# The affine step of a feed forward's normalisation, made by ScalarE instead of VectorE

### Which function is being tuned?

```python
h = shift_token(x)
mu = h.mean(-1, keepdims=True)
var = h.var(-1, keepdims=True)
h = (h - mu) / jnp.sqrt(var + 1e-05) * lg + lb
h = h @ w1 + b1                       # 128 -> 2 x 341
a, g = jnp.split(h, 2, axis=-1)
h = a * jax.nn.gelu(g, approximate=False)
x = x + h @ w2 + b2                   # 341 -> 128
```

### What was edited?

ScalarE makes scale and shift as an Identity activation, twice from the same input: once in full (`fh`) and once written as fp32r (`fh_hi`). VectorE keeps the product with the inverse deviation (`xn`) and the lower half (`fh_lo`). `xn` and `fh` get two buffers. For tile t+1 ScalarE issues its two instructions between the first and the second Gelu of tile t, and VectorE the lower half before the third gated product of tile t.

```diff
-        xn = m.sb("xn", [P, TILE])
-        fh = m.sb("fh", [P, TILE])
+        xn = m.sb("xn", [P, 2, TILE])
+        fh = m.sb("fh", [P, 2, TILE])
...
+                def affine(t):
+                    act.wait_ge(xn_done, t + 1)
+                    if t >= 2:
+                        act.wait_ge(flo_done, t - 1)
+                        act.wait_ge(up_mm, 3 * t - 3)
+                    for dst, done in ((fh[:, t % 2, :], fh_done), (fh_hi[:, t % 2, :].bitcast(F32R), fhi_done)):
+                        nc.scalar.activation(dst, xn[:, t % 2, :], ACT.Identity, scale=W["ln"][:, 0:1], bias=W["ln"][:, 1:2]
+                                             ).then_inc(done, 1)
...
                 inverse_deviation(0)
                 inverse_deviation(1)
+                affine(0)
                 square(2)
                 for t in range(NT):
                     for r in range(3):
                         u = 3 * t + r
+                        if r == 1 and t + 1 < NT:
+                            affine(t + 1)
                         act.wait_ge(up_mm, u + 1)
...
                 def normalise(t):
                     dve.wait_ge(rstd_done, t + 1)
-                    if t >= 1:
-                        dve.wait_ge(fh_done, t)
-                    nc.vector.tensor_tensor(xn[:, :], p_c[:, t % 2, :], rstd[:, t % 2, :], ALU.mult).then_inc(xn_done, 1)
-                    dve.wait_ge(xn_done, t + 1)
-                    if t >= 1:
-                        dve.wait_ge(flo_done, t)
-                    nc.vector.tensor_scalar(fh[:, :], xn[:, :], W["ln"][:, 0:1], W["ln"][:, 1:2],
-                                            ALU.mult, ALU.add).then_inc(fh_done, 1)
+                    if t >= 2:
+                        dve.wait_ge(fhi_done, t - 1)
+                    nc.vector.tensor_tensor(xn[:, t % 2, :], p_c[:, t % 2, :], rstd[:, t % 2, :], ALU.mult).then_inc(xn_done, 1)
+
+                def rest(t):
                     dve.wait_ge(fh_done, t + 1)
-                    if t >= 2:
-                        dve.wait_ge(up_mm, 3 * t - 3)
-                    upper(nc.vector, fh_hi[:, t % 2, :], fh[:, :]).then_inc(fhi_done, 1)
                     dve.wait_ge(fhi_done, t + 1)
-                    lower(nc.vector, fh_lo[:, t % 2, :], fh[:, :], fh_hi[:, t % 2, :]).then_inc(flo_done, 1)
+                    lower(nc.vector, fh_lo[:, t % 2, :], fh[:, t % 2, :], fh_hi[:, t % 2, :]).then_inc(flo_done, 1)
...
                 normalise(0)
                 normalise(1)
+                rest(0)
                 for t in range(NT):
                     for r in range(3):
+                        if r == 2 and t + 1 < NT:
+                            rest(t + 1)
                         gated(t, r)
```

### What does the profiler show before the change?

One profiled execution on the slowest core, in us unless ns is written; L12 is line 12 of the kernel. 1 busy time (PEld: TensorE's weight loads), 2 busy tenths in 40 slices (PEclk: granted clock), 3 DMA queues, 4 the chain that ended last, 5 costly groups with the idle time before them and its releaser, 6 DMA issues. The chain is left out here.

```text
span 2309.2 us, 41607 instructions
## 1 busy us (share of the span) xinstructions
PE 2001.2 (87%) x14076; PEld 1258.2 (54%) x14076; DVE 1693.7 (73%) x4335; ACT 1307.8 (57%) x2668; POOL 979.0 (42%) x879
## 2 busy tenths in 40 slices
PE   6958888876999999749999977989898799899886
PEld 3313333325777777337777735656565566556554
DVE  3639999965888888548888946686676866766766
ACT  4944344443666665314445445775777566857765
POOL 0349899823000000434445424454353544544534
PEclk9979999986999999869999998999999989999998
DMA  1023333212112110362220011101000011011000
GB/s 64 4 77 109 109 110 109 73 74 76 37 37 74 37 37 0 140 201 49 56 56 27 19 69 44 36 2 35 17 20 29 1 45 35 2 35 36 2 1 37
DMA packets 43761, 116.69 MB, mean 51 GB/s; under 512 B 4648, under 2 KB 13632, under 8 KB 41088
## 3 DMA queue, kind: packets, MB, share of 16 engines
q1 hardware_dynamic: 43552, 114.06, 16.3%
HBM read 82.71 MB, written 16.12 MB: 43 GB/s over the span
## 5 line engine op out<-in xcount | busy, mean ns | idle before, releaser
L517 POOL TENSOR_TENSOR ms_inp<-a_w,ms_Bb 128x1024 f32<-128x1024 f32 x128 | 296.0, 2344 | 30.4 <-DVE ms_st L545 19.6
L545 DVE TENSOR_TENSOR_SCAN ms_st<-ms_ring,ms_inp 128x1024 f32<-128x1024 f32 x128 | 286.6, 2279 | 21.1 <-POOL ms_inp L517 11.4
L581 PE MATMUL ms_p_y<-ms_st,k_consts 128*128 128x512 f32 x512 | 252.8, 619 | 52.3 <-DVE ms_st L545 52.3
L1732 ACT ACTIVATE at_sqq<-at_sqk,at_nb,at_rnq 128x128 f32<-128x128 f32 x512 | 247.6, 486 | 16.8 <-DVE at_nb L1839 14.9
L809 ACT ACTIVATE mo_hid<-mo_p_up,b_gw 128x512 f32<-128x512 f32 x256 | 170.0, 694 | 130.9 <-PE mo_p_up L93 130.4
L1798 DVE SCALAR_TENSOR_TENSOR at_oT<-at_bank,d_dv,d_tables 128x512 f32<-128x512 f32 x256 | 180.9, 747 | 82.4 <-ACT at_sqq L1692 43.3
L502 ACT ACTIVATE ms_ring<-a_delta 128x1024 f32<-128x1024 f32 x128 | 131.8, 1030 | 187.5 <-DVE ms_st L545 176.8
L1920 POOL TENSOR_TENSOR at_sqq<-at_sqq,at_rs 128x256 f32<-128x256 f32 x256 | 162.2, 648 | 154.1 <-DVE at_rs L1847 152.0
L1293 ACT ACTIVATE ba_pT<-ba_p_t 128x512 f32<-128x512 f32 x240 | 133.3, 597 | 163.5 <-PE ba_p_t L1177 161.6
L1144 POOL TENSOR_SCALAR_AFFINE_SELECT ba_pT<-ba_pT 128x512 f32<-128x512 f32 x224 | 138.4, 635 | 170.7 <-ACT ba_pT L1293 169.4
L581 PEld LDWEIGHTS ms_p_y<-ms_st,k_consts 128*128 128x128 f32 x512 | 89.0, 191 | 214.9 <-DVE ms_st L545 144.3
(11 more groups left out here) (259 smaller groups left out, 5125.3 us busy)
## 6 DMA issues: line engine op xcount, KB each, us to landing
ms_Bb<-B_scratch SPq DMA_DIRECT2D x16, 2048.0 KB
mo_wb<-w_scratch SPq DMA_DIRECT2D x8, 2048.0 KB
at_v_mid<-at_v SPq DMA_DIRECT2D x24, 512.0 KB, 4.4
qk_scratch<-rq_hi SPq DMA_DIRECT2D x32, 256.0 KB, 4.5
c_kst<-qk_scratch SPq DMA_DIRECT2D x16, 416.0 KB
c_qx<-qk_scratch SPq DMA_DIRECT2D x64, 104.0 KB
bw_w_full<-in_W SPq DMA_DIRECT2D x2, 2048.0 KB
qk_scratch<-rq_lo SPq DMA_DIRECT2D x16, 256.0 KB, 4.7
```

The lines of the kernel that those rows point to most:

```text
L517: nc.gpsimd.tensor_tensor(inp[:, at % NI, :], w[:, c, b * L:(b + 1) * L], Bb[:, q % 2, i, :], ALU.mult).then_inc(inp_done, 1)
L545: nc.vector.tensor_tensor_scan(st[:, at % NT, :], ring[place(b, k) % ND][:, :], inp[:, at % NI, :], 0.0, ALU.mult, ALU.add).then_inc(st_do ...
L581: last = nc.tensor.matmul(p_y[:, c, a, :], ident, st[:, at % NT, a * TILE:(a + 1) * TILE], start=False, stop=n == NS - 1)
L1732: nc.scalar.activation(pr[:, H % RP, c, :], ms[:, H % 2, c, :], ACT.Exp, bias=nb[:, H % 2, c:c + 1], scale=rnq[:, i, 4 * hf + c:4 * hf + c ...
```

### What were the times without the change?

| what | value |
|---|---|
| median of 3 runs | 2307.43 us |
| the profiled execution: time, span | 2310.93 us, 2309.2 us |
| TensorE, VectorE, ScalarE, GpSimd busy over the span | 87%, 73%, 57%, 42% |
| Gelu of the two feed forwards: starts | 1771.2 to 2293.3 us |
| one tile of the second feed forward (Gelu to Gelu, 2252.98 to 2262.68) | 9.70 us |
| one tile of the first (table load to table load, 1800.42 to 1809.64) | 9.22 us |
| VectorE, mean of one in the first: scale and shift, its rounding, its lower half | 546, 427, 692 ns |
| table load on ScalarE | 1.28 us |

### What happened to the run time?

The kernel needs nearly the same time, 0.30% more.

The changed kernel takes 2314.73 us (median of 7 runs, 2311.24 to 2317.41), the kernel before 2307.43 us (7 runs, 2304.64 to 2310.77): ratio 1.0030, 95% interval 1.0017 to 1.0042, so 3.9 to 9.7 us slower. The profiled execution of the changed kernel took 2314.73 us.

The account below looks back on a forecast made before the run. ScalarE was taken to head the second feed forward's loop of 9.70 us a tile. +4 us there, -1 us in the first feed forward and about +1 us twice at the starts gave +5 us, 2312 us, range 2305 to 2319.

Parts of the forecast that it names:

- the total and its sign: Whole kernel: +5 us to 2312 us, range 2305 to 2319; chances faster 0.17, same 0.40, slower 0.43.
- the mechanism in the second feed forward: Second feed forward: activations fit ScalarE's wait, but later second Gelu delays third product and result; 0.5 to 0.7 us a tile, +4.
- the starts: Start of each feed forward: the lower half comes behind the second tile's statistics, about +1 us twice.
- the first feed forward: First feed forward: less queueing on VectorE against a later output sum, -1 us in all.
- both forecast effects: First feed forward: TensorE's 0.38 us product wait cured in five weight-casting tiles; moved lower half delays next down projection's output sum.
- the price of the activations: ScalarE, between first and second Gelu: two new activations, priced near the Exp from SBUF, take about 1.3 us.

### Why was the prediction right, and which of its terms were not?

**The main cause.** The kernel became 7.3 us slower (interval 3.9 to 9.7) mainly because the first tile of each feed forward starts late. ScalarE makes that tile's scale and shift only after the second tile's statistics, which its program has first, and everything waits for the tile. With tile 0 alone normalised by VectorE as before, and all else changed, the kernel took 2306.53 us, 1.0004 of the time before instead of 1.0030: 6.0 us back (some 2.5 to 9.5). The same edit in a kernel that also issues the two activations behind the second Gelu, not the first, took it from 1.0028 to 0.9994 of the time before, 7.8 us back. In the profiled executions the two starts, each from the first square on ScalarE to the first Gelu of the second tile, lost 4.50 and 1.41 us, together 5.9. A second, smaller loss lies in the steady tiles of the second feed forward (10.16 us a tile instead of 9.70; 3.28 us from tile 1 to tile 7). About 3.9 us gained in the first feed forward pay for part of both.

**Right: the total and its sign.** 2312 us were forecast (2305 to 2319), slower by 5 us; 2314.73 were measured, and the stretches of the profile sum to +5.0 us. That the sum fits is in part luck: the two starts cost 5.9 us instead of the 2 forecast, and the first feed forward gained 3.9 us instead of 1.

**Right: the mechanism in the second feed forward.** The two activations were to fit ScalarE's wait of 1.93 us, the third Gelu to keep its start, and the second Gelu to end later, so that second product, cast and lower half (what the rounding to fp32r left out) delay the third product and the result. The profile shows each step: third Gelu 3.19 us after the first (3.20 before), output sum 0.73 us later relative to the first Gelu's end (some 0.75 forecast), ScalarE waiting 0.37 us for it. Of the 0.73 us only 0.53 are the third product's delay, where the forecast had all of it; the third cast took 0.72 us instead of 0.51, which the forecast did not have. The forecast was 0.5 to 0.7 us a tile, +4 us; it came to 0.46 and +3.3. With the activations moved behind the second Gelu, the same work took 9.84 us a tile and ScalarE no longer stood idle: the order, not the amount of ScalarE's work, set 0.32 of the 0.46 us.

**Mis-sized: the starts.** The prediction named them, with the right reason (the lower half comes behind the second tile's statistics), at "about +1 us twice"; they lost 4.50 and 1.41 us. The lower half alone comes 2.38 us later in the first feed forward (8.99 instead of 6.61 us after the first square) and 2.18 us later in the second (9.64 instead of 7.46). In the first, 1.8 us of this are the wait behind table load, logarithm and exponential of the second tile (product ready at 1765.31, activation at 1767.16), and 0.6 us are the activations: from the start of scale and shift to the lower half pass 1.61 us on ScalarE, 1.04 before on VectorE.

The rest is the pace of TensorE's first matmuls. In the first start its granted clock over the window was 1.00 before and 0.76 after, and the first fourteen matmuls, 0.43 us apart at the pace of 1.2 GHz instead of 0.23, took 5.69 us from the start of the first to the start of the last instead of 3.65: 2.38 and 2.04 make 4.42 of the 4.50 us. In the second start the kernel before was itself slow at first (clock 0.84 before, 0.88 after; 4.26 us for the fourteen before, 3.50 after): 2.18 less 0.76 make 1.42, where 1.41 us were lost. The clock is not the same in each execution: in the four starts profiled with tile 0 on ScalarE it was 0.76, 0.88, 0.91 and 0.84 and the start took 20.3 us in the mean; in the six with tile 0 on VectorE it was 1.00, 0.84, 0.90, 0.92, 1.00 and 0.92, and 17.6 us. The 2.7 us between these means are the fairer price of a late start than 4.50 or 1.41. No run held the clock fixed.

The Trainium skill, "TensorE: Matmul & The Clock Gate", section "What's actually happening", says that the idle state is the throttled one and activity releases it, with the two levels 1.2 and 2.4 GHz. The first start of the changed kernel agrees: after 2.17 us of idle the matmuls are 0.43 us apart, later 0.23. But its second start, after 2.08 us of idle, ran at 0.23 at once, and so did the first start of the kernel with the activations behind the second Gelu, after 2.17 us: the idle stretch just ahead does not by itself tell which level a start gets.

**Mis-sized: the first feed forward.** The forecast was -1 us for all of it; the tiles gained 1.55 us (49.89 to 48.34) and the end 2.33 us (8.06 to 5.73). In the tiles both forecast effects are there: the third up projections' waits for VectorE's product fall from 2.7 to 0.8 us over the stage, and the waits of down projections for the output sum, up to the first Gelu of tile 7, rise from 1.95 to 2.36 us. The end had no term of its own: there a down projection waits for VectorE's output sum. TensorE before:

```profile
1831.45 0.47 PE L93 MATMUL ff_p_d<-ff_hm_hi,ff_w_hi 128*128 128x512 f32 x1 [2.09 <-DVE d_y L2134]
...
1832.44 0.63 PE L93 MATMUL ff_p_u<-ff_fh_hi,ff_w_hi 128*128 128x512 f32 x1
```

and after:

```profile
1831.49 0.47 PE L93 MATMUL ff_p_d<-ff_hm_hi,ff_w_hi 128*128 128x512 f32 x1 [1.30 <-DVE d_y L2140]
...
1832.26 0.40 PE L93 MATMUL ff_p_u<-ff_fh_hi,ff_w_hi 128*128 128x512 f32 x1
```

The wait is 0.8 us shorter, and the matmuls behind it stay at the fast pace, where before they fell to 0.63 us each; the granted clock over this end was 0.79 before and 1.00 after. In all four kernels with the change this end took 5.4 to 5.7 us. The kernel before was profiled once, so whether its end is always that slow is open.

**Slightly off: the price of the activations.** They were priced by the Exp at 1.3 us for two; they take 804 ns each and 1.41 us from the first one's start to the next Gelu's (2255.34 to 2256.75). The Trainium skill, "ScalarE: Activation LUTs", section "What ACT_TABLE_LOAD costs", gives 186 ns plus 0.833 ns an element and about 93 ns for each operand that is a column of values, with 93 ns of overlap: an estimate by that page of the Trainium skill of 799 ns for 512 elements with scale and bias as columns, and the trace's 804 ns agrees. The same page of the Trainium skill, "Table sets: the hidden batching unit", says that identity is in every set; the trace agrees, with 8 and 7 table loads in the first feed forward before and after.

### What carries over to other kernels?

Before work goes to another engine, read that engine's program from the top: in the steady loop the move may fit a wait, while in the first turn it stands behind everything the engine was given first, and the start is paid nearly in full because the other engines wait for it (here 6.0 us of a loss of 7.3 came back with the first tile alone). Price the start as its own term, with the queue ahead of it, and keep the first tile on the engine that is idle there. Within the loop, place the moved work where the wait begins that it is to fill: behind the second Gelu it cost 0.14 us a tile, ahead of it 0.46, for the same work.

### What did the runs show of the hardware that was not expected?

A late first tile cost more than its own lateness in one start and less in the other. In the first feed forward the lower half came 2.4 us later and the first Gelu of the next tile 4.5 us later, with TensorE's granted clock at 0.76 instead of 1.00; in the second the lower half came 2.2 us later and that Gelu only 1.4, with the clock at 0.88 instead of 0.84.

GpSimd's lower half of the second product, 1.26 to 1.30 us elsewhere in these two stages, took 1.65 to 1.67 us in the changed kernel where it began while VectorE's lower half ran; in the last tile of each feed forward, which has no such lower half beside it, it took 1.27 and 1.26 us. In the kernel with the activations behind the second Gelu one tile of the first feed forward shows the reverse: GpSimd began first (1827.24) and took 1.27 us, and VectorE's lower half, begun at 1827.42, took 1.64 us instead of 0.69. In these rows the one of the two that began second took longer.
